# Work moved across the stage borders of a float32 scan, attention and feed-forward kernel

### What is the reference?

```
x = [16, 256, 128] float32
x = layernorm(x + selective_scan_block(x))      # 16 states, 256 channels, over 256 steps
y = x
for l in range(2):
    h = shift_token(y)                          # second 64 features from the token before
    q, k, v = split(h @ wqkv[l])                # 8 heads of 64
    q, k = rotary(l2norm(q) * q_scale, l2norm(k) * k_scale)
    y = y + local_attention(q, k, v) @ wo[l]    # window 64, looks one window back
    h = layernorm(shift_token(y)) * lg + lb
    a, g = split(h @ w1[l] + b1[l])             # 341 hidden features
    y = y + (a * gelu(g)) @ w2[l] + b2[l]
return layernorm(x + y)
```

### What does the change do?

In the first attention, tile 1 is projected and rotated, and tile 0's lengths are taken, beside the end of the last pair of the scan; half of the bias products (`bias_rows`) come after that projection. The first tile of the second attention is projected before the last two down products of the first feed-forward and rotated before that feed-forward's last sum (`next_qk`), and the three waits for that last sum at the border go; only the first value product waits for it. In each attention's last step the last `turn_p` comes ahead of the mean or variance product and of the next stage's `up`. In the second feed-forward the turns of the pairs from 2 on come after the first down product, and their means in the same step. In the final norm each pair's reciprocal root is taken on GpSimd with a power, pairs 0 to 6 are scaled there and stored pair by pair, and the last pair is worked in two halves, scaled on DVE, and stored from two queues. In the same edit `P` is allocated ahead of `t1`, `minus_half` and `row_var` are added, and `rotate` takes the layer as an argument.

```diff
@@ -361,6 +364,14 @@
             ]
         FFN_LOADED = 16 * len(ffn_list)
+        def row_unit(k):
+            return (k, 0, XB) if k < PAIRS - 1 else (PAIRS - 1, XB // 2 * (k - PAIRS + 1), XB // 2 * (k - PAIRS + 2))
+
+        def turned_rows(k):
+            return pR if k < PAIRS else pU(128, 0).rearrange("p (b d) -> p b d", b=XB)
+
+        o_pairs = out.rearrange("(i s) (b p) d -> i p (s b) d", s=2, p=128)
+
...
@@ -375,6 +386,9 @@
         def tile_at(i, j, ahead):
             return i + (j + ahead) // XB, (j + ahead) % XB
+
+        def early_tile(l, i, j):
+            return below(i, -1) or (l == 0 and below(i, 0) and j == 0)
         def at(n):
             return not isinstance(n, int) or 0 <= n < PAIRS
...
@@ -473,11 +487,12 @@
                         sp.dma_start(x0T[64:128], xT[64:128, :, 4:S + 4]).then_inc(x0_saved, 16)
                     if t + 3 > 0 and (t + 3) % 2 and t + 3 < TILES:
                         two_blocks(l, t + 3)
-            o_pairs = out.rearrange("(i s) (b p) d -> i p (s b) d", s=2, p=128)
-            for n in range(PAIRS):
-                sp.wait_ge((even_rows, odd_rows)[n % 2], n // 2 + 1)
+            for n in range(PAIRS - 1):
+                sp.wait_ge(rows_scaled, n + 1)
                 sp.dma_start(o_pairs[n], rows[:, n]).then_inc(stored, 16)
-            sp.wait_ge(stored, 16 * PAIRS)
+            sp.wait_ge(last_scaled, 1)
+            sp.dma_start(o_pairs[PAIRS - 1, :, 0:XB // 2], rows[:, PAIRS - 1, 0:XB // 2]).then_inc(stored, 16)
+            sp.wait_ge(stored, 16 * (PAIRS + 1))
         @block.tensor
...
@@ -716,6 +731,8 @@
                 def v_rows(n, j):
                     t = XB * n + j
+                    if l > 0 and below(t, 1):
+                        pe.wait_ge(FF["x_updated"], PAIRS * l)
                     if not below(t, 1):
                         pe.wait_ge(A["v_copied"], A0["v_copied"] + t)
...
+                def bias_rows(m):
+                    for c in range(2 * NC):
+                        w = CW[c % NC]
+                        c0 = 128 * (c % NC) + HID * (c // NC)
+                        k = 2 * NC * m + c
+                        mm = nc.tensor.matmul(pY[0:w, 0, k:k + 1], F[m]["w1"][:, c0:c0 + w], F[m]["lb"][:], start=True, stop=True)
+                    return mm
+
                 def state_space_end():
                     pe.wait_ge(ffn_loaded, FFN_LOADED)
                     pe.wait_ge(scan, NQ * PAIRS)
                     qk_rows(0, 0)
                     out_rows(PAIRS - 1)
-                    for l in range(DEPTH):
-                        for c in range(2 * NC):
-                            w = CW[c % NC]
-                            c0 = 128 * (c % NC) + HID * (c // NC)
-                            k = 2 * NC * l + c
-                            mm = nc.tensor.matmul(pY[0:w, 0, k:k + 1], F[l]["w1"][:, c0:c0 + w], F[l]["lb"][:], start=True, stop=True)
-                    mm.then_inc(b1_ps, 1)
+                    bias_rows(0)
                     variance_rows(PAIRS - 1)
+                    qk_rows(0, 1)
+                    bias_rows(1).then_inc(b1_ps, 1)
                     pe.wait_ge(x_done, PAIRS)
                     pe.wait_ge(tabs, 1)
                 def step(i):
                     for j in range(XB):
                         n, k = tile_at(i, j, 5)
-                        if at(n) and not (l == 0 and below(i, -1)):
+                        if at(n) and not early_tile(l, i, j):
                             qk_rows(n, k)
+                        last = isinstance(i, int) and i == PAIRS - 1 and j == XB - 1
+                        if last:
+                            turn_p(i, j)
                         if at(i - 1):
                             v_before = min(XB * i + j + 4, TILES) if isinstance(i, int) else XB * i + j + 4
                             if j == 3:
...
@@ -834,11 +858,11 @@
                                 mean(l, i - 1, v_before)
                             if j == 0:
                                 project(i - 1)
-                        if isinstance(i, int) and i == PAIRS - 1 and j == XB - 1:
+                        if last:
                             up(l, 0, 0)
-                        if at(i):
+                        if at(i) and not last:
                             turn_p(i, j)
-                        if isinstance(i, int) and i == PAIRS - 1 and j == XB - 1:
+                        if last:
                             pe.wait_ge(A["masked"], A0["masked"] + TILES)
                             up(l, 0, 1)
                         n, k = tile_at(i, j, 2)
...
@@ -878,39 +902,64 @@
                     down(i, 0)
                     if below(i, 2):
                         variance(l, PAIRS - 1, TILES)
+                    elif l == DEPTH - 1 and i > 2:
+                        turn(i - 1)
                     up(l, i, 2)
                     down(i, 1)
-                def turn(n):
-
-                    pe.wait_ge(Q["x_updated"], Q0["x_updated"] + n + 1)
+                def turn(k):
+
+                    n, a, e = row_unit(k)
+                    if n < PAIRS - 1:
+                        pe.wait_ge(Q["x_updated"], Q0["x_updated"] + n + 1)
+                    else:
+                        pe.wait_ge(last_summed, k - PAIRS + 2)
                     if n == 0:
                         pe.wait_ge(LNS["log_variance"], PAIRS * DEPTH)
                     else:
                         pe.wait_ge(rows_centred, n)
-                    for b in range(XB):
-                        mm = nc.tensor.transpose(pR[:, b, :], fin[n % 2][:, 128 * b:128 * b + 128], ident[:])
+                    if k == PAIRS:
+                        pe.wait_ge(Q["hidden"], Q0["hidden"] + NC * PAIRS)
+                    for b in range(a, e):
+                        mm = nc.tensor.transpose(turned_rows(k)[:, b, :], fin[n % 2][:, 128 * b:128 * b + 128], ident[:])
                     mm.then_inc(fin_turned, 1)
+
+                def next_qk():
+
+                    pe.wait_ge(Q["hidden"], Q0["hidden"] + NC * (PAIRS - 1) + 1)
+                    pe.wait_ge(h_loaded[0], 16 * (PAIRS * (l + 1) + 1))
+                    for c in range(2):
+                        mm = nc.tensor.matmul(pA[:, c, :], hT[:, 0, :], F[l + 1]["wqkv"][:, INNER * c:INNER * (c + 1)],
+                                              start=True, stop=True)
+                    mm.then_inc(ATT["qk_made"], 1)
                 down(0, 0)
                 down(0, 1)
                 if l < DEPTH - 1:
                     step(1)
-                    with pe.Fori(2, PAIRS) as i:
+                    with pe.Fori(2, PAIRS - 1) as i:
                         step(i)
-                    down(PAIRS - 1, NC - 1)
+                    i = PAIRS - 1
+                    up(l, i, 0)
+                    down(i - 1, NC - 1)
+                    up(l, i, 1)
+                    down(i, 0)
+                    up(l, i, 2)
+                    next_qk()
+                    down(i, 1)
+                    down(i, 2)
                 else:
                     for i in range(1, PAIRS):
                         step(i)
-                        turn(i - 1)
+                        if i < 3:
+                            turn(i - 1)
                     down(PAIRS - 1, NC - 1)
                     turn(PAIRS - 1)
+                    turn(PAIRS)
             for l in range(DEPTH):
                 attention(l)
                 feed(l)
-                if l < DEPTH - 1:
-                    pe.wait_ge(FF["x_updated"], PAIRS * (l + 1))
         @block.scalar
...
                             square(t + 5)
                         if at(i):
                             o_copy(t, j)
@@ -1226,6 +1275,8 @@
                 if l == 0:
                     square(0)
                     rsqrt(PAIRS - 1)
+                    lengths(0, 0)
+                    square(1)
                     act.wait_ge(x_done, PAIRS)
                     act.wait_ge(ffn_loaded, FFN_LOADED)
                 stretches(act, step, 1)
...
-                    if n > 0:
-                        act.wait_ge(dev_squared, n)
-                    for b in range(XB):
+                def row_squares(k):
+                    n, a, e = row_unit(k)
+                    act.wait_ge(rows_centred, k + 1)
+                    if k > 0:
+                        act.wait_ge(dev_squared, k)
+                    for b in range(a, e):
                         mm = nc.scalar.activation(dev[:, b, :], rows[:, n, b, :], ACT.Square, accum_out=dev_sum[:, n, b:b + 1])
                     mm.then_inc(dev_squared, 1)
-
-                def row_scales(k, a, b):
-                    act.wait_ge(dev_squared, b)
-                    nc.scalar.activation(row_rstd[:, a:b], dev_sum[:, a:b], ACT.Ln, scale=1.0 / D, bias=eps[:]).then_inc(row_logs, 1)
-                    act.wait_ge(row_logs, k + 1)
-                    nc.scalar.activation(row_rstd[:, a:b], row_rstd[:, a:b], ACT.Exp, scale=-0.5).then_inc(rstd_rows, 1)
```

(149 more changed lines are left out.)

### Where does the old version spend its time?

The page is one execution under the profiler, slowest core; times in us unless marked ns, Lnnn a source line. Parts: engine busy times, 40 slices in busy tenths (PEclk is TensorE's granted clock), DMA queues, the critical chain, the costliest instruction groups (busy, mean ns, idle before and its releaser), DMA issues. The chain is left out here.

```text
span 1196.1 us, 23538 instructions
## 1 busy us (share of the span) xinstructions
PE 1106.0 (92%) x8062; PEld 622.9 (52%) x8062; DVE 955.0 (80%) x982; ACT 895.8 (75%) x2232; POOL 897.4 (75%) x760
## 2 busy tenths in 40 slices
PE   8899999999999897899999997897899999997995
PEld 4454554545454443566666665332466666665442
DVE  3899999999999994988888883345888888885355
ACT  3989898898989852788888887422688988888443
POOL 1799999999999974998898884002998988885601
PEclk9999999999999998999999999998999999999998
DMA  4631412213132202201110000000111100100002
GB/s 103 228 125 46 132 63 88 103 47 124 45 123 71 80 1 41 65 22 28 25 26 22 20 21 10 10 0 2 28 29 25 27 18 24 26 21 10 1 1 70
DMA packets 41727, 58.31 MB, mean 49 GB/s; under 512 B 7386, under 2 KB 28612, under 8 KB 41668
## 3 DMA queue, kind: packets, MB, share of 16 engines
q1 hardware_dynamic: 39588, 57.21, 16.1%
q10 hardware_dynamic: 2080, 0.35, 0.2%
HBM read 40.51 MB, written 2.36 MB: 36 GB/s over the span
## 5 line engine op out<-in xcount | busy, mean ns | idle before, releaser
L1323 DVE TENSOR_TENSOR_SCAN hb<-dA,pB 128x1024 f32<-128x1024 f32 x128 | 290.7, 2283 | 12.7 <-PE pB L566 7.5
L1669 POOL TENSOR_TENSOR hb<-hb,csb 128x1024 f32<-128x1024 f32 x104 | 244.2, 2361 | 15.1 <-DVE hb L1323 15.0
L585 PE MATMUL pY<-hb,ident 128*128 128x512 f32 x464 | 221.5, 596 | 4.2 <-POOL hb L1667 4.0
L1702 POOL TENSOR_TENSOR qk<-t 128x1024 f32<-128x1024 f32 x64 | 151.2, 2363 | 98.6 <-DVE t L1441 98.6
L1191 ACT ACTIVATE P<-P,less 128x128 f32<-128x128 f32 x512 | 198.1, 392 | 1.4 <-DVE less L1462 1.4
L990 ACT ACTIVATE dA<-delta,nA 128x510 f32<-128x510 f32 x256 | 164.4, 709 | 23.0 <-DVE hb L1323 20.7
L1730 POOL TENSOR_TENSOR P<-P,rs 128x1024 f32<-128x1024 f32 x64 | 121.4, 1897 | 55.5 <-DVE rs L1477 55.5
L713 PE MATMUL pA<-wqkv,hT 128*128 128x512 f32 x256 | 127.0, 620 | 22.2 <-ACT qk_sq L1164 16.9
L585 PEld LDWEIGHTS pY<-hb,ident 128*128 128x128 f32 x464 | 84.4, 191 | 82.7 <-issue 69.6
L1725 POOL TENSOR_TENSOR qk<-qk,rn 128x1024 f32<-128x1024 f32 x64 | 122.8, 1918 | 5.0
L1314 DVE TENSOR_TENSOR pB<-du,pB 128x1024 f32<-128x1024 f32 x80 | 96.9, 1212 | 5.0 <-PE pB L569 4.8
(11 more groups left out here) (185 smaller groups left out, 2495.9 us busy)
## 6 DMA issues: line engine op xcount, KB each, us to landing
csb<-c_rows SPq DMA_DIRECT2D x64, 512.0 KB, 3.8
Vm<-V SPq DMA_DIRECT2D x64, 128.0 KB, 2.4
hT<-xT SPq DMA_DIRECT2D x64, 64.0 KB, 1.8
x0T<-xT SPq DMA_DIRECT2D x2, 1024.0 KB, 11.5
out<-rows SPq DMA_DIRECT2D x8, 256.0 KB, 3.6
xin<-in_L_attn_x SPq DMA_DIRECT2D x7, 256.0 KB, 4.4
wqkv<-in_L_ffn_wqkv SPq DMA_DIRECT2D x2, 768.0 KB
w1f<-in_L_ffn_w SPq DMA_DIRECT2D x2, 341.0 KB
```

What stands on the lines that cost most here:

```text
L585: mm = nc.tensor.matmul(pY[:, q // NG, :], ident[:], hb[HB[q]][:, k, :], start=False, stop=(q % NG == NG - 1 and k == states - 1), skip_gr ...
L1323: nc.vector.tensor_tensor_scan(hb[HB[q]][:].rearrange("p k t -> p (k t)"), dA[q % NDA][:].rearrange("p k s t -> p (k s t)"), pB[:, q % 2]. ...
L1669: nc.gpsimd.tensor_tensor(state[:], state[:], csb[:, q % NG], ALU.mult).then_inc(hc_done, 1)
L1702: nc.gpsimd.tensor_tensor(qk[j][:], t1[j % 2][:], t2[j % 2][:], ALU.add).then_inc(A["qk_rotated"], 1)
```

### What were the times without the change?

| | |
|---|---|
| time, median of 3 (lowest to highest) | 1192.95 us (1192.32 to 1195.86) |
| the profiled execution: its own time / its span | 1197.92 us / 1196.1 us |
| granted TensorE clock, mean | 0.983 |
| PE busy | 1106.0 us (92%) |
| DVE busy | 955.0 us (80%) |
| ACT busy | 895.8 us (75%) |
| POOL busy | 897.4 us (75%) |

### Did it help?

Faster: a run takes 0.84% less time than it did.

The changed kernel took 1184.68 us, the median of 6 runs (1180.93 to 1185.76), where the kernel before took 1193.03 us beside it (1190.24 to 1195.86). The ratio is 0.9916, 95% interval 0.9893 to 0.994: 10.0 us less (7.2 to 12.8). The forecast was 1179 us, 14.1 us less, with a range of 1175 to 1185; the time is inside the range, at its slow end. The profiled execution took 1185.17 us, its span 1183.3 us.

A forecast was written before the change was run, and what follows sets the result against it. The prediction took engines waiting for one another at the kernel's borders as the bound, with PE full inside stages. It summed 4.8 + 3.8 + 0 + 5.5 = 14.1 us, from 1192.95 to 1179 us, range 1175 to 1185.

The forecast's parts named there:

- First border: Scan to first attention: second tile's rotation right behind the norm, 3.9 us, and norm some 0.9 us earlier; together 4.8 us.
- Second border: First feed-forward to second attention: first projection at the last down products' slot, second near 824.5 instead of 828.27; 3.8 us.
- the clock in the fill: Both borders: projections, 3.75 us at the reduced clock, others 1.98, stay at full clock; the range's 1175 us end.
- Last turn: Each attention's end: the turn ahead of the norm gains nothing, as PE is the limit and the same products change order.
- The end: After the last product: stored pair by pair, only half-pair work is left, 1196.1 becomes about 1190.5; 5.5 us.
- root and scale: Final norm, last half pair: a scale term of 1.2 us between squares (1.1) and a small store (2.2).
- Turns inside the second feed-forward: Last feed-forward: turns change place within a full PE; no gain or cost was put in the sum.
- The strongest way to slower: Both attentions' first tiles at PE's lower clock, GpSimd's scaling holding up DVE in the last pairs: 1197 us; slower at 0.02.

The follow-up runs named there:

- the change without its turns' part: The changed kernel with only the last turn of each attention put back behind the variance product and first up products: 1181.01 us, ratio 0.9868 to the kernel before.
- the turns alone: The kernel before with only the last turn of each attention put ahead of the mean or variance product and first up products: 1194.76 us, ratio 1.0007.

### Why the forecast held in its direction and was too large by some 3 us

The change made the kernel 10.0 us faster in one comparison (7.2 to 12.8) and 11.7 in a second (8.0 to 15.4); 14.1 were forecast. The main cause is that waits at three separate places became shorter, each shown alone: with only the first border's edits the kernel took 6.2 us less (3.9 to 8.4), with only the second border's 3.9 (1.7 to 6.2), and with only the end's 4.3 (2.5 to 6.1). That is 14.4 in sum, with wide intervals. By the traces, which leave out where the scan happened to end, the parts are worth 4.2, 3.4 and 4.4 us: 12.0 in sum. Of the 2.1 us between this and the forecast, 0.6 are missing at the first border, 0.4 at the second and 1.1 at the end.

- **First border, forecast 4.8 us.** The forecast let the second tile's rotation start right behind the norm, 3.9 us earlier, and the norm 0.9 us earlier. It does, and the norm comes 0.8 us earlier: from the last output product (start of its square on ScalarE) to the rotation it was 10.0 us and is 5.4. Of these 4.6 us, 4.2 are left at tile 4 and stay to tile 31 to within 0.05 us. The trace shows where 0.4 went: the third projection took 3.75 us, at a granted clock of 0.50 all through (below), where in the kernel before it took 3.37, part of it at the full clock. In a second profiled execution of the change it took 3.36, and the whole 4.6 us are there at tile 4. The third projection before, and in that second execution:

```profile
471.77 3.37 PE L713 MATMUL pA<-wqkv,hT 128*128 128x512 f32 x4 [2.42 <-ACT qk_sq L1164]
```

```profile
463.23 3.36 PE L728 MATMUL pA<-wqkv,hT 128*128 128x512 f32 x4 [2.48 <-ACT qk_sq L1213]
```

The clock moves the kernel before too: with only the end's edits, and this border as it was, the third projection took 1.96 us and the stretch 30.8 us instead of 31.6.
- **Second border, forecast 3.8 us.** The place and the size were right at the second projection: 4.0 us earlier. Of that 3.4 are left at tile 4 in three executions. The second projection is at 1.2 GHz there (3.58 us), but so it was before (3.75 us); what is lost is lost at the third, which took 3.37 us where it had taken 1.95. With only the second border's edits the second projection took 1.96 us and the third 3.12, and the stretch was 5.3 us shorter than before's. The forecast's sum had no term for the clock in the fill; it stood only in the range. Of the three waits for the feed-forward's last sum that were said to go at this border, only PE's and ScalarE's go. DVE's stands in both kernels, behind the moved rotation and behind that sum, which is DVE's own work.
- **Last turn (transpose of the last tile's weights) ahead of the norm, forecast nothing.** Nearly right: alone it made 0.8 us more, interval 1.6 less to 3.2 more. Its trace and the others show a small cost. From an attention's last mask to the next feed-forward's first hidden chunk it takes 17.53 us in five such stretches with the turn in its old place, and 17.67 in four with the new, where the clock stays up or falls 2.1 to 2.2 us behind the mask: 0.14 us at each attention. Beyond this only the order of the same products changes.
- **The end, forecast 5.5 us.** This is a step that failed in size: 4.4 us. From the end of the last product to the end of the span it took 13.5 us, was to take 7.9 and takes 8.6; of the forecast's terms, sum and turn took 1.1 us (forecast 1.2), means 2.1 (2.1), squares 0.7 (1.1), root and scale 2.4 (1.2), store 2.3 (2.2). The other 0.6 us stand under the next point. The forecast let root and scale of the last half follow its squares at once and left out the queue on GpSimd:

```profile
1173.85 0.19 POOL L1829 TENSOR_SCALAR row_var<-dev_sum 128x4 f32<-128x4 f32 x1 [5.77 <-ACT dev L1304]
...
1174.13 1.01 POOL L1832 TENSOR_TENSOR row_rstd<-row_var,minus_half 128x4 f32<-128x4 f32 x1
...
1175.21 1.04 POOL L1836 TENSOR_TENSOR rows<-rows,row_rstd 128x512 f32<-128x512 f32 x1
...
1177.58 1.04 POOL L1836 TENSOR_TENSOR rows<-rows,row_rstd 128x512 f32<-128x512 f32 x1
...
1178.23 0.29 ACT L1304 ACTIVATE dev<-rows 128x128 f32<-128x128 f32 x1
1178.43 0.19 ACT L1304 ACTIVATION_READ_ACCUMULATOR dev<-rows 128x1 f32 x1
1178.58 0.19 POOL L1829 TENSOR_SCALAR row_var<-dev_sum 128x2 f32<-128x2 f32 x1
1178.86 0.70 POOL L1832 TENSOR_TENSOR row_rstd<-row_var,minus_half 128x2 f32<-128x2 f32 x1
...
1179.81 0.76 POOL L1832 TENSOR_TENSOR row_rstd<-row_var,minus_half 128x2 f32<-128x2 f32 x1
...
1180.60 0.42 DVE L1626 TENSOR_TENSOR rows<-rows,row_rstd 128x256 f32<-128x256 f32 x1 [0.59 <-POOL row_rstd L1832]
```

These are rows of the changed kernel's timeline. The power takes 1.01 us for four columns and 0.70 to 0.76 us for two. GpSimd works through two whole pairs without a pause, 1173.85 to 1178.62, then both halves. The last square's sum is there at 1178.62, and the last rows are scaled only at 1181.02: 2.4 us for a term of 1.2. Of these, 0.9 us are a wait until GpSimd has done the first half (1179.53), and 1.5 us the last half's own variance, power and scale. The chain of waits of that execution says it too: it follows GpSimd from 1173.85 to 1180.58. ScalarE has nothing left to compute from 1178.62 on, and DVE only the two scales of 0.42 us.

```profile
1174.13 1.02 POOL row_rstd L1832
...
1175.21 1.04 POOL rows L1836
1176.25 0.17 POOL row_var L1829
...
1176.49 1.02 POOL row_rstd L1832
...
1177.58 1.04 POOL rows L1836
1178.62 0.17 POOL row_var L1829
...
1178.86 0.70 POOL row_rstd L1832
```

The Trainium skill, page "GPSIMD Engine Reference", section 3.1, has GpSimd's two-input elementwise operation on 2048 columns about twice as long as DVE's, and names two software dispatch hops for an instruction of GpSimd where DVE has one. Here the scale of 512 columns took 1.04 us on GpSimd and, in the kernel before, 0.69 us on DVE, a smaller ratio; no run shows the hops themselves.

- **Turns inside the second feed-forward, forecast nothing.** Also too low by a little. The feed-forward and the attention's end ahead of it take 0.7 us more to the last hidden chunk with the end's edits, in all four executions that have them (82.84 to 82.99 us for 82.13). Of this, 0.44 us are the seventh turn (transpose of a finished pair), which now comes ahead of that chunk and not behind it. But it is not merely moved. In its old place it ran while PE would have waited for that chunk; now PE waits for it: the third of the last four products starts 0.63 us behind the second, at 1173.63, where 0.43 is the pace at full clock, and the fourth 0.53 behind the third, 0.3 us in all.

```profile
1172.57 2.18 PE L895 MATMUL pO<-hid,w2f 128*128 128x512 f32 x4
...
1172.83 0.75 DVE L1584 SCALAR_TENSOR_TENSOR hid<-pGU,b1f,gl 85x512 f32<-85x512 f32 x1 [0.15 <-PE pGU L702]
```

Another 0.27 us is a wait of PE in pair 3, for DVE's sum of the pair before, seen in the timelines: from pair 3's first product to pair 4's it takes 8.44 us, where each later pair takes 8.17. These 0.6 us are why 4.9 us won behind the last product (13.5 less 8.6) are 4.4 in the end.
- **The strongest way to slower** was PE at the lower clock in the first tiles of both attentions and GpSimd holding up DVE, 1197 us. The clock does fall there, as it fell before, and takes some of the gain back; DVE waits for GpSimd's power 1.70 and 0.59 us ahead of the two last scales; nothing came near the 18 us that this way needed.

What stays open is the last microsecond or two of the times. The three parts have 14.4 us by their medians and 12.0 by their traces, and the two comparisons of the whole change 10.0 and 11.7, with both intervals around 12.0. The kernel before itself took 1193.03 us in the first of these (6 runs), and 1194.67 in the second and 1194.55 beside the single parts (17 and 29 runs).

For the profiled executions the sum closes. From the rotation of tile 0 to the end of the span the changed kernel's two are 11.0 and 13.6 us shorter than that of the kernel before. Of the 2.5 us between them, 2.2 lie between the mask of tile 31 and the first feed-forward's last hidden chunk (84.50 and 82.34 us for the same work) and 0.4 at the third projection; both are the clock's. In the first of these stretches the eight executions lie between 82.2 and 84.6 us with no order by what was changed. From the first hidden chunk on they agree to 0.02 us, and what differs is how often and where the clock falls ahead of it (next section). The second attention's end shows the same once: 83.73 us with only the second border's edits, for 82.13.

Also open is why the change without its turns' part came out 15.8 us faster in five runs (13.4 to 18.3), since from the rotation of tile 0 on its trace agrees with the changed kernel's to 0.2 us. Its runs lie in the range of the changed kernel's own.

### What carries over to other kernels?

At a stage border, look for the first step of the next stage that needs only early data, and put it in the last slot before the border at which its engines are free; in a pipelined stage with a fixed pace the lead is kept to the end, as the 248.0 us of 27 tiles show in eight executions. Where an engine is without idle time, a new order of its work gives nothing (here it cost 0.14 us at each attention), but work that stood in an engine's wait should stay there: the turn moved out of such a place cost 0.3 us. When a common last step is split by part, cost each small operation on the engine that gets it, and its queue: at the end of this kernel 2.4 us went by where 1.2 were reckoned, 0.9 of them in GpSimd's queue.

### What did the runs show of the hardware?

The granted clock of TensorE fell to half (1.2 GHz) and rose again at places that differ from one execution to the next of the same kernel. At the first border of the changed kernel it fell while PE was idle, 2.48 us up to the third projection: the granted clock was 1.00 in the microsecond from 462 us, 0.95 in the next and 0.50 in the one from 464. The windows show the clock behind it (columns: window, us, then busy us of PE, PEld, DVE, ACT, POOL, and granted clock, DMA share, GB/s):

```profile
464.00:466.00 2.00, 0.62 (x1) 0.50 (x2) 2.00 (x11) 1.02 (x1) 1.74 (x1) 0.50 0.59 126
466.00:468.00 2.00, 2.00 (x3) 0.67 (x2) 0.49 (x1) 0.00 (x0) 1.92 (x3) 0.50 0.87 156
468.00:470.00 2.00, 2.00 (x4) 0.89 (x3) 0.83 (x1) 0.00 (x0) 1.71 (x5) 0.50 0.86 156
470.00:472.00 2.00, 1.72 (x9) 0.86 (x8) 2.00 (x4) 0.83 (x3) 0.38 (x2) 0.82 0.89 176
```

The Trainium skill, page "TensorE: Matmul & The Clock Gate", section "What's actually happening", has two clock levels only, 1.2 and 2.4 GHz; the rows of this case agree, with 0.50 or 1.00 in every stretch that lies within one level.

At the end of the first attention the clock fell in seven of the eight executions, and not always at the same place. Two rows of the same product show it: the mean of the changed kernel, and that of the kernel before with the end's part alone.

```profile
731.95 1.91 PE L710 MATMUL pV<-xT,ones_mean 128*128 128x512 f32 x2
```

```profile
730.72 1.13 PE L710 MATMUL pV<-xT,ones_mean 128*128 128x512 f32 x2
```

From the mask of tile 31 to the first hidden chunk it took 17.5 us with no fall (the end's part alone), 17.7 with one fall 2.1 us behind the mask (the change, second execution), 18.2 with one fall 1 us behind it (the first border alone), 18.9 to 19.0 with one fall some 6.5 us behind it (the kernel before, the second border alone, the turns alone), and 19.8 to 19.9 with two (the change, and the change without its turns' part). So a fall costs nothing at one place and over 1 us at another. Together with the start of tile 0's rotation, which lies anywhere from 450.0 to 455.8 us in the eight profiled executions, this is large enough for the 5 to 10 us over which a kernel's own times spread; the executions without a trace cannot show it. It is why parts of 4 us are read from stretches and not from two spans.

GpSimd and DVE slowed each other where both scaled rows at the end of the kernel before. A pair took 0.69 us in DVE's first scale, which began ahead of GpSimd's, and 1.04 us on GpSimd in the changed kernel, where it scales alone. In the kernel before, where both ran, GpSimd's four took 5.37 us and DVE's last three 3.77 us, about 1.3 us each. No run shows how much of the end's gain comes from this.

```profile
1185.38 0.69 DVE L1569 TENSOR_TENSOR rows<-rows,row_rstd 128x512 f32<-128x512 f32 x1 [1.30 <-ACT row_rstd L1259]
1185.49 5.37 POOL L1766 TENSOR_TENSOR rows<-rows,row_rstd 128x512 f32<-128x512 f32 x4 [58.20 <-ACT row_rstd L1259]
...
1187.63 3.77 DVE L1569 TENSOR_TENSOR rows<-rows,row_rstd 128x512 f32<-128x512 f32 x3
```
